# Keys and values of twelve heads as products of high and low parts, with the head weights transferred in two halves

**Profile.** The page is one execution under the profiler, slowest core; times in us unless marked ns, Lnnn a source line. Parts: engine busy times, 40 slices in busy tenths (PEclk is TensorE's granted clock), DMA queues, the critical chain, the costliest instruction groups (busy, mean ns, idle before and its releaser), DMA issues.

```text
span 388.2 us, 6368 instructions
## 1 busy us (share of the span) xinstructions
PE 371.1 (96%) x2116; PEld 292.6 (75%) x2116; DVE 265.9 (69%) x426; ACT 187.8 (48%) x347; POOL 90.1 (23%) x158
## 2 busy tenths in 40 slices
PE   8799999999999989999999999999799899999997
PEld 7578888888887656666788888885465666789886
DVE  1595976976979887989953433247789999675451
ACT  2267667667667433223445565644442235545230
POOL 1040414404405105211110100000633114616000
PEclk9899999999999999999999999999989999999999
DMA  7951321321321020000003353550000000000001
GB/s 247 372 121 52 108 63 50 108 60 48 109 61 50 11 98 2 1 0 0 2 0 105 111 152 120 169 210 0 2 0 1 0 0 0 2 1 27 28 2 54
DMA packets 13061, 24.72 MB, mean 64 GB/s; under 512 B 5744, under 2 KB 7920, under 8 KB 12656
## 3 DMA queue, kind: packets, MB, share of 16 engines
q1 hardware_dynamic: 11952, 24.12, 19.5%
q10 hardware_dynamic: 1088, 0.31, 0.4%
HBM read 23.38 MB, written 1.05 MB: 63 GB/s over the span
## 4 chain that ended last, share of the span: by engine, by line
PE 80%; DVE 8%; ACT 4%; issue 3%; DMA 2%; POOL 1%; ACTq 0%; DVEq 0%; POOLq 0%
PE bank L1206 31%; PE s_banks L1206 29%; PE bank L1274 3%; PE bank L1500 3%; DMA hcols<-in_heads_dram 2%; PE s_banks L1211 2%; PE bank L1212 2%; PE bank L1213 2%; PE bank L1211 2%; PE s_banks L1213 2%; PE s_banks L1212 2%; DVE pxm L1059 1%; DVE sm L1050 1%; ACT pxm L677 1%; DVE mx L1043 1%
## 5 line engine op out<-in xcount | busy, mean ns | idle before, releaser
L1206 PE MATMUL bank<-VW,pT 128*128 128x256 f32 (+1 forms) x256 | 60.5, 389 | 3.0 <-ACT pT L684 2.3
L1206 PE MATMUL s_banks<-ctxT,ring 128*128 128x256 f32 x240 | 59.0, 379 | 0.0
L1206 PEld LDWEIGHTS bank<-VW,pT 128*128 128x128 f32 x256 | 48.1, 193 | 12.8 <-issue 4.3
L1206 PE MATMUL s_banks<-AC,hT 128*128 (+1 forms) x124 | 56.1, 593 | 0.3 <-issue 0.3
L1206 PEld LDWEIGHTS s_banks<-ctxT,ring 128*128 128x128 f32 x240 | 44.9, 190 | 6.3 <-issue 0.5
L926 DVE COPY VW<-bank 64x512 f32<-64x512 f32 (+1 forms) x32 | 21.8, 683 | 40.2 <-PE bank L1206 39.9
L684 ACT COPY pT<-bank 128x512 f32<-128x512 f32 x32 | 17.5, 589 | 64.9 <-PE bank L1500 64.9
L370 POOL TENSOR_TENSOR ve<-mv,eps 128x1 f32<-128x1 f32 x20 | 3.8, 190 | 162.5 <-DVE mv L809 162.5
L1206 PEld LDWEIGHTS s_banks<-AC,hT 128*128 128x128 f32 x124 | 23.2, 190 | 22.9 <-issue 22.2
L1206 PE MATMUL bank<-ring,vT 128*128 128x256 f32 x128 | 32.7, 380 | 0.0
L589 ACT COPY VW<-bank 64x512 f32 (+1 forms) x32 | 18.6, 581 | 25.3 <-PE bank L1206 25.1
(11 more groups left out here) (153 smaller groups left out, 750.3 us busy)
## 6 DMA issues: line engine op xcount, KB each, us to landing
ring<-in_heads_dram SPq DMA_DIRECT2D x32, 512.0 KB, 3.5
fc<-in_fc_dram SPq DMA_DIRECT2D x2, 1024.0 KB, 6.5
X<-in_x_tok_dram SPq DMA_DIRECT2D x1, 1024.0 KB, 10.4
out_dram<-X SPq DMA_DIRECT2D x8, 128.0 KB, 1.9
xT<-in_xT_dram SPq DMA_DIRECT2D x1, 768.0 KB, 11.6
w<-in_w_dram SPq DMA_DIRECT2D x1, 640.0 KB, 5.1
rows<-in_rows_dram SPq DMA_DIRECT2D x4, 128.0 KB, 9.8
ctxT<-in_ctxT_dram SPq DMA_DIRECT2D x1, 256.0 KB, 2.7
```

The costliest lines, as they stand in the source:

```text
L1206: return nc.tensor.matmul(out, lhsT, rhs, start=(k == 0), stop=(k == n - 1), **kw)
```

**Old kernel.**

| What | Value |
|---|---|
| median of three runs | 390.44 us (389.29 to 390.56) |
| the profiled execution: its time, its span | 390.04 us, 388.2 us |
| TensorE, VectorE, ScalarE, GpSimd busy, share of the span | 96%, 69%, 48%, 23% |
| granted TensorE clock, mean of the core | 0.991 of full speed |
| 220 to 230 us: PE, DVE, ACT busy | 10.00, 4.14, 5.81 us |
| 230 to 240 us: PE, DVE, ACT busy | 10.00, 3.32, 6.06 us |
| 240 to 250 us: PE, DVE, ACT busy; transfers, share of 16 engines | 10.00, 2.77, 5.70 us; 0.44 |
| a head's weights, from issue to landing | 3.5 us |
| ScalarE, copy of 128x512 in the heads of the second layer, mean | 585 ns |
| VectorE, subtraction that makes a low part of 128x512 in the MLP, mean | 719 ns |

**Computes.**

```python
B, Q, S2 = 4, 256, 64               # batches, rows of x, context rows of each batch
D, H, K, F = 256, 16, 128, 1024     # model width, heads, head width, MLP width

def _cross_attention(q_in, kv_in, wq, bq, wk, bk, wv, bv, wo, bo, bias_k, bias_v):
    qh = (q_in @ wq + bq).reshape(b, q_len, H, K)
    kh = (kv_in @ wk + bk).reshape(b, t, H, K)
    vh = (kv_in @ wv + bv).reshape(b, t, H, K)
    # one more key and value per head: bias_k, bias_v
    logits = jnp.einsum('bqhk,bthk->bhqt', qh, kh) / jnp.sqrt(K)
    weights = jax.nn.softmax(logits, axis=-1)
    return jnp.einsum('bhqt,bthk->bqhk', weights, vh).reshape(b, q_len, H * K) @ wo + bo

x = grouped_query_attention(x, ctx)                          # layer norm behind it
x = x + _cross_attention(layer_norm(x), ctx, ...)            # heads 0 to 15 of the kernel
x = x + _cross_attention(layer_norm(x), ctx, ...)            # heads 16 to 31 of the kernel
x = x + gelu(layer_norm(x) @ w_fc1 + b_fc1) @ w_fc2 + b_fc2
```

**Change tried.** For heads 20 to 31 the weights come in two transfers: wk and wv (`kv_of`), and wq and wo (`qo_of`), each of 1 KB pieces. ScalarE rounds wk and wv to fp32r (`wh`), VectorE subtracts that from the original (`wl`), and the context is split once in the same way. Keys and values of these heads are made by `mm3`: high by high, low by high, high by low. The buffer's wk and wv halves are free when the low part is made. Keys and values of heads 16 to 19 stay fp32 products.

```diff
+SPLIT_FROM = H + SLOTS
+def kv_of(t):
+    return t[:, 0:W_MAT].rearrange("p (a c) -> p a c", a=2)[:, :, 0:D]
+def qo_of(t):
+    return t[:, 0:W_MAT].rearrange("p (a c) -> p a c", a=2)[:, :, D:]
...
+        wh, wl = (over(n, [P, SLOTS // 2, 2, 2, D], where) for n, where in (("wh", "xT"), ("wl", "mask")))
+        ctxTh, ctxTl = over("ctxTh", [P, DC, CK], "z0"), over("ctxTl", [P, DC, CK], "o0_0")
...
-            with sp.Fori(1, ROUNDS) as r:
+            with sp.Fori(1, H // SLOTS + 1) as r:
...
+            def keys_values(h):
+                w = h % SLOTS
+                if h < SPLIT_FROM + SLOTS:
+                    sp.wait_ge(vT_mm, h - SLOTS + 1)
+                else:
+                    sp.wait_ge(w_lo, h - SLOTS - SPLIT_FROM + 1)
+                sp.dma_start(kv_of(ring[w]), kv_of(heads_d[h, :, 0:W_MAT])).then_inc(kv_in[w], 16)
+            def query_out(h):
+                w = h % SLOTS
+                sp.wait_ge(vw_mm, h - SLOTS + 1)
+                sp.wait_ge(bias_added, h - SLOTS + 1)
+                sp.dma_start(qo_of(ring[w]), qo_of(heads_d[h, :, 0:W_MAT])).then_inc(w_in[w], 16)
+            for h in range(SPLIT_FROM, SPLIT_FROM + 2):
+                keys_values(h)
+            for h in range(SPLIT_FROM, LAYERS * H):
+                query_out(h)
+                if h + 2 < LAYERS * H:
+                    keys_values(h + 2)
...
# ScalarE
-            def pair1(k, at, w, last=False):
+            def pair1(k, at, w, last=False, high=None):
...
                     kT_copies(h + 2, after, 1)
+                if high:
+                    high(h + SLOTS, w)
                 ac_copy(h + 1, bass.ds(2 * at + 1, 1), w + 1, 1)
...
                     vT_copies(h + 2, after, 1)
+                if high:
+                    high(h + SLOTS + 1, w + 1)
                 bqk_copy(k, bass.ds(2 * at, 2), 1)
...
+            def high(h, w):
+                act.wait_ge(kv_in[w], 4 * (h - w) - 4 * SPLIT_FROM + 16)
+                act.wait_ge(vT_mm, h - SLOTS + 1)
+                nc.scalar.copy(wh[:, w // 2, w % 2], kv_of(ring[w])).then_inc(w_hi, 1)
...
             act.wait_ge(o_mm, TILES)
+            nc.scalar.copy(ctxTh[:], ctxT[:]).then_inc(ctx_hi, 1)
...
# VectorE
+            def low(h, w):
+                dve.wait_ge(w_hi, h - SPLIT_FROM + 1)
+                nc.vector.tensor_tensor(wl[:, w // 2, w % 2], kv_of(ring[w]), wh[:, w // 2, w % 2].bitcast(F32),
+                                        ALU.subtract).then_inc(w_lo, 1)
...
                     vw_even(h + j, hp, w + j, 1)
+                    if split:
+                        low(h + SLOTS + j, w + j)
...
+            dve.wait_ge(ctx_hi, 1)
+            nc.vector.tensor_tensor(ctxTl[:], ctxT[:], ctxTh[:].bitcast(F32), ALU.subtract).then_inc(ctx_lo, 1)
...
# TensorE
+            def keys3(h, w):
+                pe.wait_ge(w_lo, h - SPLIT_FROM + 1)
+                pe.wait_ge(kT_out, h - w % 2)
+                for c in range(DC):
+                    at = slice(c * K, (c + 1) * K)
+                    last = mm3(kT_ps(1, w), (wh[:, w // 2, w % 2, 0, at], wl[:, w // 2, w % 2, 0, at]),
+                               (ctxTh[:, c], ctxTl[:, c]), c, DC, skip_group_check=True)
+                last.then_inc(kT_mm, 1)
...
# vals3 is the same with wv and vT
...
             def ac(h, w, layer=0):
                 pe.wait_ge(kT_out, h + 1)
+                if layer == 1:
+                    pe.wait_ge(w_in[w], (h - w) * 4 + 16)
...
                 ac(h, w, 1)
-                keys(h + 2, after, 1)
+                keys_of(h + 2, after)
                 vw(h, w, 1)
...
-                keys(h + 3, after + 1, 1)
+                keys_of(h + 3, after + 1)
                 ac(h + 1, w + 1, 1)
-                vals(h + 2, after, 1)
+                vals_of(h + 2, after)
                 vw(h + 1, w + 1, 1)
-                vals(h + 3, after + 1, 1)
+                vals_of(h + 3, after + 1)
                 bqk(k, h, w, 1)
...
-            with pe.Fori(SLOTS, LAYERS * SLOTS - 1) as r:
-                for k in range(2):
-                    pair1(2 * r + k, 2 * k)
+            pair1(HP, 0, split=False)
+            pe.wait_ge(ctx_lo, 1)
+            with pe.Fori(SLOTS, LAYERS * SLOTS - 2) as r:
+                for k in range(1, 3):
+                    pair1(2 * r + k, 2 * (k % 2))
+            pair1(LAYERS * HP - 3, 2)
```

More of the change, by code:

```diff
@@ L10 @@
 from contextlib import ExitStack
+from functools import partial
 import concourse.bass as bass
@@ L281, in build @@
         xb2_done = sem("xb2_done")
+        kv_in = [sem(f"kv_in{w}") for w in range(SLOTS)]
+        ctx_hi, ctx_lo, w_hi, w_lo = (sem(n) for n in ("ctx_hi", "ctx_lo", "w_hi", "w_lo"))
         fc_hi, fc_lo, hTm_hi, hTm_lo, g_hi, g_lo = (
@@ L757, in pair1 @@
                         vw_odd(h + j, hp, w + j, 1)
+            def high(h, w):
+                act.wait_ge(kv_in[w], 4 * (h - w) - 4 * SPLIT_FROM + 16)
+                act.wait_ge(vT_mm, h - SLOTS + 1)
+                nc.scalar.copy(wh[:, w // 2, w % 2], kv_of(ring[w])).then_inc(w_hi, 1)
             vT_copies(H, 0, 1)
             act.wait_ge(o_mm, TILES)
+            nc.scalar.copy(ctxTh[:], ctxT[:]).then_inc(ctx_hi, 1)
             with act.Fori(SLOTS, LAYERS * SLOTS - 1) as r:
                 for k in range(2):
-                    pair1(2 * r + k, 2 * r + k - HP, 2 * k)
+                    pair1(2 * r + k, 2 * r + k - HP, 2 * k, high=high)
             pair1(LAYERS * HP - 2, HP - 2, 0)
@@ L1143, in _, with pair1 @@
             attention(0)
-            def pair1(k, at, w):
+            def low(h, w):
+                dve.wait_ge(w_hi, h - SPLIT_FROM + 1)
+                nc.vector.tensor_tensor(wl[:, w // 2, w % 2], kv_of(ring[w]), wh[:, w // 2, w % 2].bitcast(F32),
+                                        ALU.subtract).then_inc(w_lo, 1)
+            def pair1(k, at, w, split=True):
                 h, hp = 2 * k, bass.ds(at, 1)
@@ L1162, in _ @@
                     pair1(2 * r + k, 2 * r + k - HP, 2 * k)
-            pair1(LAYERS * HP - 2, HP - 2, 0)
+            pair1(LAYERS * HP - 2, HP - 2, 0, split=False)
             first_half(1)
@@ L1330, in vals, with vals3 @@
                 last.then_inc(vT_mm, 1)
+            def keys3(h, w):
[6 more added lines that the diff above has]
+                last.then_inc(kT_mm, 1)
+            def vals3(h, w):
+                pe.wait_ge(vT_out, h - w % 2)
+                for c in range(DC):
+                    at = slice(c * K, (c + 1) * K)
+                    last = mm3(vT_ps(1, w), (wh[:, w // 2, w % 2, 1, at], wl[:, w // 2, w % 2, 1, at]),
+                               (ctxTh[:, c], ctxTl[:, c]), c, DC, skip_group_check=True)
+                last.then_inc(vT_mm, 1)
             def ac(h, w, layer=0):
                 pe.wait_ge(kT_out, h + 1)
+                if layer == 1:
+                    pe.wait_ge(w_in[w], (h - w) * 4 + 16)
                 if layer == 1:
@@ L1626, in _, with pair1 @@
             attention(0)
-            def pair1(k, w, ahead=False, last=False):
+            def pair1(k, w, ahead=False, last=False, split=True):
                 h, after = 2 * k, (w + 2) % SLOTS
+                keys_of, vals_of = (keys3, vals3) if split else (partial(keys, layer=1), partial(vals, layer=1))
                 if last:
```

**Effect.** Run time went down by 1.0%.

The changed kernel takes 386.42 us (median of four runs, 385.77 to 387.0) where the kernel before takes 390.35 us (median of four runs, 389.29 to 390.56). The ratio is 0.9897, with a 95% interval of 0.9858 to 0.9935: 3.9 us or 1.0% faster, with 2.5 to 5.5 us inside the interval. Runs of both kernels differ in their mean granted clock, and at the same one the gap is 3.8 us (at 0.991: medians of 390.78 us in five further runs of the kernel before and 386.95 us in two of the changed one) and 3.7 us (at 0.995 to 0.996: 389.59 us in five and 385.86 us in two). The profiled execution took 386.89 us, its span is 385.1 us, against 390.04 and 388.2 us before.

A forecast was written before the change was run, and what follows sets the result against it. TensorE, busy without a gap from 210 to 260 us, was taken to set the time. Shorter split groups save 3.6 us, entries cost 1.9 us, net 1.7 us: 388.7 us, from 386.6 to 391.2.

The forecast's parts named there:

- this term: TensorE, heads' keys and values: a split group takes 0.15 us less than an fp32 group, 3.6 us over 24 groups.
- An entry thus costs about 0.08 us, 24 entries 1.9 us: TensorE going from fp32 products into a split group: about 0.08 us lost each time, 1.9 us over 24.
- The return to fp32 products: TensorE going from split back to fp32 products: at 0.14 us each, 24 cost 3.4 us, giving 392.1 us; slower had 0.17.
- The side work: Per pair of heads, ScalarE's two roundings (585 ns) and VectorE's two subtractions (719 ns) fit idle time; no steady TensorE wait.
- Transfers and the context's split: Transfers in smaller pieces, keys and values requested earlier; two context splits at the start, off TensorE's path.

**Why the prediction was partly wrong.**

The direction was right and the size was not: 1.7 us faster was forecast, to 388.7 us, with 386.6 us as the fast end of the range; measured were 386.42 us, 3.9 us faster.

**What the gain is.** Forty-eight products of 128x128 by 128x256 now take three split records of 0.119 us each in place of two fp32 records of 0.216 us. In groups of two products that is 0.71 us and not 0.86, 0.15 us less, and 24 groups make 3.65 us. In the traces the stage of these heads is 3.49 us shorter, and TensorE takes 7.15 to 7.18 us for a pair of heads and not 7.77. With everything of the change in place but the form of the products, the kernel took 390.32 us and a pair 7.77 us, as before the change (ratio 1.0005, 0.9985 to 1.0025). That is the main cause, and the forecast had this term right, as 3.6 us.

**The step that failed: "An entry thus costs about 0.08 us, 24 entries 1.9 us".** The term should have been zero; without it the same sum gives 386.8 us. It came from one place in the last layer, where a row of sixteen fp32 records is followed by split ones: sixteen times 0.216 us from the row's start gave 341.90, and the split records seemed 0.08 us late. But the row was not one gapless train: its first record, which comes behind a wait, takes longer than the others. The trace of the kernel before has that record, the other fifteen, and, from the middle of the row, the last eight as

```profile
338.45 0.45 PE L1206 MATMUL bank<-VW,pT 128*128 128x256 f32 x1 [0.33 <-ACT pT L684]
338.74 3.40 PE L1206 MATMUL bank<-VW,pT 128*128 128x256 f32 x15
340.25 1.89 PE L1206 MATMUL bank<-VW,pT 128*128 128x256 f32 x8
```

From the first record to the second it takes 338.74 - 338.45 = 0.29 us and not 0.216; behind it the step is 0.216 us throughout. From 340.25 the sum fits: 340.25 + 1.73 + 0.235 = 342.21, just where the second split record starts. So the 0.08 us lay at the start of the row, not at the entry. The row showed it even unsplit: fifteen steps and one duration of 0.38 us would be 3.62 us, and it says 3.69. Another row of the same products in the same trace, behind 0.11 us of idle time and with no split product near it, has the same excess, 3.48 us for fifteen records where the gapless fifteen above take 3.40:

```profile
200.70 3.48 PE L1206 MATMUL bank<-VW,pT 128*128 128x256 f32 x15
```

With the same products put in an order with two, four and eight entries in a pair of heads, a pair took 7.16, 7.15 and 7.17 us; a cost of 0.08 us would have made 6.99 and 7.47 of the first and the last.

**The return to fp32 products**, named as the strongest way to a slower kernel at 0.14 us, costs nothing either: a pair's 7.15 us have both directions in them, and the records alone, five fp32 groups at 0.863 us and four split ones at 0.711, add up to 7.16.

**The side work** was judged rightly. The odd head's low part was forecast to be ready some 0.8 us before its use. In the trace of the changed kernel VectorE has it at 234.69 + 0.69 = 235.38, and TensorE loads the first weights of that group at 236.11, 0.73 us later:

```profile
234.69 0.69 DVE L1199 TENSOR_TENSOR wl<-ring,wh 128x512 fp32r<-128x512 f32 x1 [1.35 <-ACT wh L807]
...
236.11 0.19 PEld L1272 LDWEIGHTS s_banks<-ctxTh,wh 128*128 128x128 f32 x1
```

That margin is not large, and one pair, where VectorE comes late from a layer norm, has only 0.17 us of it left, from 228.07 + 0.69 = 228.76 to 228.93, which the forecast did not see:

```profile
228.07 0.69 DVE L1199 TENSOR_TENSOR wl<-ring,wh 128x512 fp32r<-128x512 f32 x1
...
228.93 0.19 PEld L1272 LDWEIGHTS s_banks<-ctxTh,wh 128*128 128x128 f32 x1
```

Both kernels with another order of the products on TensorE used it up. Asking for the low parts 0.43 us earlier, with twice as many entries, made that pair 0.45 us longer; making the odd head's product with wo later, with half as many, so that VectorE ended this low part some 0.6 us later in the pair, made it 0.40 us longer. Transfers and the context's split are off the path, as forecast: the kernel with both and with fp32 products was as fast as the one before.

The Trainium skill, "FP8 and Floating Point Precision", section "TensorE Precision Notes", says that true fp32 goes through the array four times. The rows come near it: an fp32 product takes 0.43 us, 3.6 times a split one's 0.119 us. The Trainium skill, "TensorE: Matmul & The Clock Gate", section "Back-to-back issue gap", gives 262 cycles for 256 columns on a warm engine as the gap of an isolated matmul, without the weight load, an estimate of 0.109 us at 2.4 GHz. The split records here follow each other at 0.119 us, with a new weight load for each, and the measurement decides.

**What to carry to other kernels.**

When TensorE is busy without a gap and the engines that would split the operands are not, three split products in place of one fp32 product give what the cadence of their records says: here 0.43 us becomes 0.36 us, and alternating them with fp32 products costs nothing that the rows can show. Before a small difference between two starts is priced as a cost and multiplied by a count, see that the train of records it is measured from has no wait in it: compare the row's duration with steps times cadence, or take the longest gapless stretch, from one record of a kind to the next of the same kind. A margin of 0.7 us between a side engine and the bottleneck, read in one pair, does not hold for the pair where the side engine is late (0.17 us here), and not for another order of the work: look for the smallest one.

**What the runs showed of the hardware that was not expected.**

The first split record behind an fp32 record is listed almost with the start of that record (0.03 us behind it) and with 0.47 us of duration in place of 0.28. Its start in the trace is not the time at which it takes the engine: the two records together hold the engine 0.33 us, the sum of both cadences.

The first record behind a wait takes 0.07 to 0.10 us longer in the rows of both forms: 0.29 us to the next start and not 0.216 for an fp32 product of 256 columns (338.45 to 338.74 before the change), and 0.22 us and not 0.119 for a split one (226.86 to 227.08 in the order with twice the entries). The prediction took it for the cost of an entry.
